# Layer with a block-masked weight and gated low-rank terms on 8 cores: which operand stays in the PE array, and what is loaded first

### What does this kernel compute?

```python
x = L0_attn_data                      # 8 x 2048 x 4096, float32
xn = (x - mean(x)) / sqrt(var(x) + 1e-5)          # over the last axis
# attn: 32 x 32 blocks of the weight are kept where the mask has a nonzero
bm = mask.reshape(128, 32, 128, 32).sum(axis=(1, 3)) > 0
w = (weight.reshape(128, 32, 128, 32) * bm[:, None, :, None]).reshape(4096, 4096)
attn = einsum('bsk,nk->bsn', xn, w) + bias
# ffn: dense W, and 8 experts of rank 16, mixed by a softmax of q.k per expert
result = einsum('bsi,oi->bso', xn, W) + b
q, k = (xn @ Wq.T), (xn @ Wk.T)       # each reshaped to 8 experts x 32
g = softmax((q * k).sum(-1) / sqrt(32))            # over the 8 experts
h = einsum('bsi,eri->bser', xn, A)
out = x + attn + result + einsum('bse,bser,eor->bso', g, h, Bm)
```

### What was edited?

- The main products swap their operands: a 128 x 128 block of weights is held, and 512 tokens of xn are streamed. An output tile is 128 columns by 512 tokens, and four token groups use a sub-chunk of 128 columns. A unit is still 1 MB of the two weights and 512 KB of mask, but now covers a quarter of the contraction for 128 columns instead of a sixteenth for 512. XN is laid out in groups of 512 tokens.
- The main stage starts with four output tiles abreast, which share the four units of one sub-chunk; after that it takes one output tile after another. Masks 0 to 7 are summed before it, and mask u + 12 is loaded ahead of unit u. VectorE mixes 8 units ahead of TensorE and empties a bank 4 tiles late.
- The bias is now one value per partition, added in the same VectorE instruction that empties the bank; the additions on GpSimd and the broadcast loads of the bias go away. There are 9 residual buffers instead of 7.
- In the first stage pieces 0 to 19 of x (five tiles) are loaded without a hold. The first three wqk pieces are issued once piece 16 of x has landed, piece 20 of x waits for wqk piece 4, and piece 24 for the first half of A. The five tiles then go through the wqk pieces together.

```diff
--- before.py
+++ after.py
...
-NCH = 8
 NJ = 16
+NS = 32
+NU = 4 * NS
+NOUT = 4 * NS
+NHALF = NU // 8
 NSTG = 6
-NXR = 7
+NXS = 2
+NLENT = 24
 NXR2 = 4
-NLENT = 16
+NXR = 9
 RING = 20
 EPS = 1e-5
 ISQ32 = float(1.0 / np.sqrt(32.0))
...
+FIRST_MASKS = 8
+MASK_LEAD = 12
+MIX_LEAD = 8
+EVAC_LAG = 4
+AHEAD = 5
+
+
+MASKS_BEHIND = [0, 0, 0, 0, 0, 0, 0, 1, 1, 1, 1, 1, 1, 1, 1, 0]
+HELD_BACK = {20: "qw4", 24: "hw0"}
+HALVED = 2
+SUMS_IN = [0, 0, 0, 0, 0, 0, 0, 0, 1, 1, 1, 1, 1, 1, 1, 1]
 ON_POOL = [2, 3, 2, 3, 3, 3, 3, 3, 3, 3, 3, 2, 3, 3, 3, 2]
 ON_ACT = [2, 2, 2, 2, 2, 2, 2, 2, 2, 1, 2, 2, 2, 2, 2, 1]
-STAIR = [(0, 0, 4), (1, 0, 4), (0, 4, 5), (1, 4, 5), (0, 5, 7), (1, 5, 7), (2, 0, 7), (3, 0, 7), (0, 7, 8), (1, 7, 8), (2, 7, 8), (3, 7, 8)]
-JOINED_BEFORE = {(0, 0): [0], (1, 0): [1], (0, 6): [2], (1, 6): [3], (3, 3): [4], (0, 7): [5], (4, 4): [6], (5, 5): [7], (6, 3): [8], (7, 3): [9], (8, 4): [10], (9, 4): [11], (10, 3): [12], (11, 5): [13], (12, 5): [14], (13, 7): [15]}
-H_PARTS_BEHIND = [0, 0, 0, 1, 2, 1, 0, 1, 1, 1, 0, 1, 0, 0, 0, 0]
-Q_STEP = [5, 6, 7, 8, 9, 9, 10, 11, 12, 13, 14]
-V_STEP = [6, 7, 8, 9, 10, 11, 12, 13, 14, 15]
+STAIR = [(ti, p, p + 1) for p in range(4) for ti in range(4)] + [(4, 0, 4)] + [(ti, p, p + 1) for p in range(4, 8) for ti in range(5)]
+JOINED_BEFORE = {(0, 0): [0, 1, 2, 3], (0, 2): [4], (0, 6): [5], (6, 3): [7], (7, 2): [8], (8, 3): [9], (9, 2): [10], (10, 2): [11], (11, 2): [12], (12, 2): [13], (13, 1): [14], (14, 0): [15]}
+JOINED_BEFORE_H = {2: [6]}
+H_PARTS_BEHIND = [0, 0, 0, 0, 0, 4, 0, 0, 1, 1, 1, 1, 1, 1, 0, 0]
+Q_BEHIND = {5: [0, 1, 2, 3, 4], 8: [5], 9: [6], 10: [7], 11: [8], 12: [9], 13: [10], 14: [11]}
+V_STEP = [6, 6, 6, 6, 6, 9, 10, 11, 12, 13, 14, 15]
...
+def masks_at(u):
+
+    if u < 4:
+        return range(0)
+    first = FIRST_MASKS if u == 4 else u + MASK_LEAD
+    return range(first, min(u + MASK_LEAD + 1, NU))
...
+    for u in range(NU):
+        for m in masks_at(u):
+            put(("m", m), "v_mask", m + 1)
+        put(("w", u), "v_mix", u + 1)
+        put(("W", u), "v_mix", u + 1)
...
-    xn_words = XN.ap().rearrange("p (t j k) -> p t j k", t=NT, j=NJ)
-    xn = XN.ap().bitcast(BF16).rearrange("p (t j k two) -> p t j two k", t=NT, j=NJ, two=2)
+    xn_words = XN.ap().rearrange("p (g j k) -> p g j k", g=4, j=NJ)
+    xn = XN.ap().bitcast(BF16).rearrange("p (g j k two) -> p g j two k", g=4, j=NJ, two=2)
...
+        if b < NSTG + NXS:
+            return XR2.ap()[:, (b - NSTG) * 1024:(b - NSTG + 1) * 1024]
+        at = lent_group(b) * 8192 + (b - NSTG - NXS) % 8 * 1024
...
                     if s in HELD_BACK:
-                        sync.wait_ge(S["qw%d" % HELD_BACK[s]], 16)
+                        sync.wait_ge(S[HELD_BACK[s]], 16)
...
+            for u in range(NU):
+                for m in masks_at(u):
+                    load(("m", m), mask_d[m].bitcast(F32))
+                load(("w", u), wa_d[u])
+                load(("W", u), wf_d[u])
...
+            for r in range(3):
                 squares(r)
                 normalise(r)
+            g.wait_ge(S["st%d" % SLOT["x", 16]], 16)
+            for i in range(3):
+                qk_load(i)
+            squares(3)
+            normalise(3)
+            for i in range(3, 6):
+                qk_load(i)
+            squares(4)
+            normalise(4)
+            g.wait_ge(S["st%d" % SLOT["x", 22]], 16 * USE["x", 22])
+            for i in range(6, 8):
+                qk_load(i)
             for i in range(0, 2):
                 wh_load(i)
-            for r in range(4, 6):
+            for r in range(5, 8):
                 squares(r)
                 normalise(r)
             halve_mask(0)
-            squares(6)
-            normalise(6)
+            squares(8)
+            normalise(8)
             halve_mask(1)
-            squares(7)
-            normalise(7)
-            halve_mask(2)
-            for r in range(8, 16):
+            for r in range(9, 16):
                 squares(r)
                 normalise(r)
-            g.wait_ge(S["v_x"], NSUB)
-            bias_load(0)
+            g.wait_ge(S["c_ld"], 48)
+            g.tensor_tensor(BIAS.ap()[:, 2 * NS:3 * NS], BIAS.ap()[:, 0:NS],
+                            BIAS.ap()[:, NS:2 * NS], op=ALU.add).then_inc(S["g_bias"], 1)
             g.wait_ge(S["v_post"], NT)
             bmt_load(0)
             g.wait_ge(S["v_wx"], 1)
-            bias_load(1)
             bmt_load(1)
...
+            for c in range(2, 8):
+                g.wait_ge(S["p_acc"], 16 * (c - 1))
+                bmt_load(c)
...
+            a.wait_ge(S["v_mix"], 4)
+            for j in range(NXR2):
+                res_load(j)
...
+            def mix(u):
+                for m in masks_at(u):
+                    mask_sum(m)
+                if u and u % 8 == 0:
+                    blocks_on(u // 8)
+                mask_w(u)
+                add_w(u)
 
             def evac(j):
                 v.wait_ge(S["p_acc"], j + 1)
-                v.wait_ge(S["g_xb"], j + 1)
-                v.tensor_tensor(xres(j), bank(j % 7), xres(j), op=ALU.add)\
-                    .then_inc(S["v_ev"], 1)
+                v.wait_ge(S["xr%d" % (j % NXR)], 16 * (j // NXR + 1))
+                if j == 0:
+                    v.wait_ge(S["g_bias"], 1)
+                v.scalar_tensor_tensor(xres(j), out_bank(j), bias_of(j // 4), xres(j),
+                                       op0=ALU.add, op1=ALU.add).then_inc(S["v_ev"], 1)
...
             m = 0
             for r in range(NT):
-                if 1 <= r <= 3:
+                if 1 <= r <= AHEAD + 1:
                     turn(r - 1)
+                if r == AHEAD + 1:
+                    for ti in range(AHEAD):
+                        scores(ti)
                 moments(r)
-                if r > 3:
+                if r > AHEAD + 1:
                     turn(r - 1)
-                for ti in range(len(V_STEP)):
+                for ti in range(AHEAD, len(V_STEP)):
                     if V_STEP[ti] == r:
                         scores(ti)
                 for _ in range(SUMS_IN[r]):
-                    mask_sum(0, m)
+                    mask_sum(m)
                     m += 1
                 factors(r)
...
+            blocks_on(0)
             scores(12)
             scores(13)
...
+            mask_w(0)
+            add_w(0)
+            mask_w(1)
+            add_w(1)
             scores(14)
-            mix(0, 2)
+            mask_w(2)
+            add_w(2)
             scores(15)
-            mix(0, 3)
...
+            mask_w(3)
+            add_w(3)
...
+            mix(4)
             gate_h(0)
-            mix(0, 10)
-            mix(0, 11)
+            mix(5)
             gate_h(1)
...
+            mix(6)
+            mix(7)
+            for step in range(NOUT + EVAC_LAG):
+                if step >= EVAC_LAG:
+                    evac(step - EVAC_LAG)
+                if step + MIX_LEAD < NU:
+                    mix(step + MIX_LEAD)
...
-                        mm = t.matmul(bank(ti % 5), xn[:, ti, j, two, :], wc[:, j, two, :],
+                        at = ti % 4 * 128
+                        mm = t.matmul(bank(ti % 5), xn[:, ti // 4, j, two, at:at + 128],
+                                      wc[:, j, two, :],
...
+                    mm = t.matmul(h_bank(gi), wh[:, q, :], xn[:, gi, q // 2, q % 2, :],
...
+            def main(j, v):
+
+                u = 4 * (j // 4) + v
+                if j % 4 == 0:
+                    t.wait_ge(S["v_mix"], u + 1)
+                for jj in range(4):
+                    for two in range(2):
+                        at = (u % RING) * 1024 + two * 512 + jj * 128
+                        mm = t.matmul(out_bank(j), WR.ap()[:, at:at + 128],
+                                      xn[:, j % 4, 4 * v + jj, two, :],
+                                      start=(v == 0 and jj == 0 and two == 0), stop=False)
+                if j % 4 == 3:
+                    mm.then_inc(S["p_free"], 1)
 
             def low_rank(j):
-                c, ti = divmod(j, NT)
-                if ti == 0:
+                s, g = divmod(j, 4)
+                c = s // 4
+                if j % 16 == 0:
                     t.wait_ge(S["bt%d" % (c % 2)], 16 * (c // 2 + 1))
                 if j == 0:
                     t.wait_ge(S["v_wh"], 2)
-                t.matmul(bank(j % 7), WH.ap()[:, ti * 128:(ti + 1) * 128], bmt_c(c),
+                t.matmul(out_bank(j), bmt_c(c)[:, s % 4 * 128:s % 4 * 128 + 128],
+                         WH.ap()[:, g * 512:(g + 1) * 512],
...
+            for v in range(4):
+                for j in range(4):
+                    if v == 0:
+                        t.wait_ge(S["v_post"], j + 12)
+                    main(j, v)
+                    if (v, j) == (0, 3):
+                        turn_w(0)
+                    if (v, j) == (1, 1):
+                        turn_w(1)
+                    if (v, j) == (3, 1):
+                        blocks(1)
```

(152 more changed lines are left out.)

185 lines of the change are left out of this document (36 added, 149 removed).

### What does the profiler show before the change?

How to read it: one execution, slowest core, us unless ns; L and a number is a source line. 1 busy time by engine, 2 the same in 40 slices (tenths; PEclk the granted TensorE clock), 3 DMA queues, 4 the chain that set the end, 5 groups by cost and what they waited for, 6 DMA issues and landing times.

```text
span 1135.1 us, 14864 instructions; the slowest of 8 cores (1125.4 to 1135.1 us)
## 1 busy us (share of the span) xinstructions
PE 1071.8 (94%) x4920; PEld 483.3 (43%) x4920; DVE 696.0 (61%) x773; ACT 106.4 (9%) x196; POOL 270.3 (24%) x248
## 2 busy tenths in 40 slices
PE   0579999989999999999999999999999999999998
PEld 0234444434444444444444444444444444444443
DVE  2366987877777558655865586548654865485001
ACT  3465671000000000000000000000000000000000
POOL 2245441030222121212221122121221221222110
PEclk9879999999999999999999999999999999999999
DMA  9999769999999989997999799978997999885222
GB/s 239 240 292 330 259 203 275 280 291 324 327 318 332 314 285 305 297 338 269 295 307 340 260 299 319 330 258 296 308 324 281 286 323 309 292 285 197 74 74 74
DMA packets 106267, 313.59 MB, mean 276 GB/s; under 512 B 12112, under 2 KB 13264, under 8 KB 106192
## 3 DMA queue, kind: packets, MB, share of 16 engines
q1 hardware_dynamic: 64800, 234.98, 62.5%
q10 hardware_dynamic: 37008, 67.19, 17.2%
q0 software_dynamic: 4384, 10.49, 5.8%
HBM read 285.34 MB, written 33.55 MB: 281 GB/s over the span
## 4 chain that ended last, share of the span: by engine, by line
PE 73%; DMA 14%; DVE 6%; issue 3%; POOL 2%; ACT 1%; SPq 0%; DVEq 0%; ACTq 0%; POOLq 0%
PE PS L775 67%; DMA STG<-wf 6%; DMA STG<-mask 3%; PE PS L727 3%; PE PS L785 2%; DVE STG L590 2%; POOL R L343 1%; DMA XN<-xs 1%; DMA STG<-xs 1%; DMA WR<-wqk 1%; DVE WR L603 1%; DVE MS L573 1%; DVE XN L548 1%; DMA STG<-wa 1%; PE PS L745 0%
## 5 line engine op out<-in xcount | busy, mean ns | idle before, releaser
L775 PE MATMUL PS<-WR,XN 128*128 128x512 bf16 x4096 | 909.3, 379 | 9.1 <-DVE WR L603 6.6
L775 PEld LDWEIGHTS PS<-WR,XN 128*128 128x128 bf16 x4096 | 400.5, 98 | 494.6 <-issue 15.8
L603 DVE TENSOR_TENSOR WR<-STG 128x1024 bf16<-128x1024 f32 x128 | 185.8, 1451 | 37.3 <-DMA STG<-wf 25.4
L413 POOL TENSOR_TENSOR XR<-XR,R 128x512 f32<-128x512 f32 x74 | 106.4, 1455 | 364.8 <-DMA XR<-xr 364.8
L590 DVE TENSOR_TENSOR STG<-STG,BME 128x1024 f32<-128x1024 f32 x128 | 172.1, 1345 | 21.3 <-DMA STG<-wa 20.0
L573 DVE TENSOR_REDUCE MS<-STG 128x16 bf16<-128x1024 int32 (+1 forms) x122 | 144.9, 1208 | 58.2 <-DMA STG<-mask 57.7
L413 POOL TENSOR_TENSOR R<-R 128x512 f32<-128x512 f32 x54 | 80.6, 1493 | 272.9 <-DMA R<-xr 272.9
L610 DVE TENSOR_TENSOR XR<-PS,XR 128x512 f32<-128x512 f32 x74 | 50.9, 689 | 146.3 <-PE PS L785 146.0
L727 PE MATMUL PS<-WR,XN 128*128 128x512 bf16 x512 | 124.5, 403 | 13.3 <-DVE XN L548 11.8
L610 DVE TENSOR_TENSOR R<-PS,R 128x512 f32<-128x512 f32 x54 | 37.1, 687 | 97.5 <-PE PS L785 97.5
L727 PEld LDWEIGHTS PS<-WR,XN 128*128 128x128 bf16 x512 | 52.6, 105 | 78.0 <-issue 27.2
(11 more groups left out here) (53 smaller groups left out, 235.4 us busy)
## 6 DMA issues: line engine op xcount, KB each, us to landing
STG<-wa SPq DMA_DIRECT2D x128, 512.0 KB, 7.3
STG<-wf SPq DMA_DIRECT2D x128, 512.0 KB, 8.6
STG<-mask SPq DMA_DIRECT2D x122, 512.0 KB, 11.2
XN<-xs SPq DMA_DIRECT2D x38, 512.0 KB, 15.3
XR<-xr ACTq DMA_DIRECT2D x74, 256.0 KB, 8.7
out<-XR ACTq DMA_DIRECT2D x74, 256.0 KB, 7.4
R<-xr ACTq DMA_DIRECT2D x54, 256.0 KB, 7.7
out<-R ACTq DMA_DIRECT2D x54, 256.0 KB, 7.0
```

The lines of the kernel that those rows point to most:

```text
L413: g.tensor_tensor(xres(j), xres(j), bias_c(c), op=ALU.add)\
L603: v.tensor_tensor(WR.ap()[:, (u % RING) * 1024:(u % RING + 1) * 1024], stage(("w", c, j)), stage(("W", c, j)), op=ALU.add)\
L775: return t.matmul(bank(j % 7), xn[:, ti, u % NJ, two, :], wc[:, u % RING, two, :], start=(u % NJ == 0 and two == 0), stop=False)
```

### What were the times without the change?

| what | value |
|---|---|
| time, median of 3 runs | 1138.18 us (1137.77 to 1139.48) |
| profiled execution, slowest core's span | 1135.1 us |
| spans of the 8 cores | 1125.4 to 1135.1 us |
| PE busy | 1071.8 us, 94% of the span |
| DVE, POOL, ACT busy | 696.0, 270.3, 106.4 us |
| DMA moved | 313.59 MB, mean 276 GB/s |
| first product of the query/key stage | 27.91 us |
| first product of the main stage | 202.79 us |

### What was expected?

TensorE was taken to set the time, with 909 us of main work staying and only idle time able to move. From 1138 us, 11 us (main stage) and 6 us (first stage) came off: 1121 us, range 1112 to 1134.

### Did it help?

Slower: a run takes 6.1% more time than it did.

The kernel after takes 1207.59 us (median of 4 runs, 1205.38 to 1211.22) against 1137.97 us for the kernel before on the same chip: a ratio of 1.0614, 95% interval 1.0593 to 1.0636. It is 70 us slower; 17 us faster was forecast. In the profiled execution the slowest core's span is 1207.6 us, 72.5 us longer than before.

A forecast was written before the change was run, and what follows sets the result against it.

The forecast's parts named there:

- the products of A, which already hold weights and stream xn, run at the same pace: 40 in 9.19 us: Main stage: A's products keep the main products' pace of 0.2153 us each, so the operand swap as such changes nothing.
- a gain of 6 us: First stage: despite a later first product, the main stage starts at 197 instead of 202.79 us.
- The start of PE: First stage: first wqk piece, so the first product, near 44 us, 16 us later than the 27.91 of before.
- 144 us of work, 2 us of slow clock and 7 us of waits: First stage: what PE still has from its first product near 44 us until the main stage starts at 197.
- the 238 GB/s that the prediction took for x: First stage: DMA rate at which the first 17 pieces of x, 8.9 MB, land near 37 us.
- a gain of 11 us: Main stage: about 19 us of idle time shrink to a loss of 8 us.
- a unit now feeds 6.9 us of products: Start of main stage: a unit feeds four tiles with 32 products, where 14 products or 3.0 us were fed before.
- masks 8 to 19 were due in the first 30 us: Start of main stage: these masks and units 4 to 7 are still due then, so 8 us of loss stay.
- the additions of the bias on GpSimd: Bias additions leaving GpSimd, 1455 ns each, are off the path; no gain expected.
- the tail after the last product stays: End of the kernel, after the main products: no change expected.
- The strongest way to the other side: Main stage starts near 208, first weights and masks late, a 22 us loss: 1146 us; slower overall given 0.08.

### Why was the prediction wrong?

**The main cause: the streamed operand is now read with a step of two elements.** xn lies in SBUF as pairs of bf16 values that belong to two different products, so the 512 tokens of one product are every second value; before, xn was the held operand and the streamed weights were adjacent. A product with the step takes 0.2256 us, one without 0.2156, at a granted clock of 1.00 (2.4 GHz) and with no idle time in both. That is 0.32 us per output tile and 41 us of the 70. With the swap kept and only the read made contiguous, the kernel fell from 1.0614 to 1.0225 times the kernel before, and its products to 0.2156 us each; with the kernel before made to stream its weights with that step, its products went to 0.225 to 0.227 us, and it took 1176.4 us, in the one run that counts, against 1145.1 us on that chip. (Both runs mix values of two products and so compute other sums; counts, bytes and waits are the same.) So it is the step and not which operand is held. Nor is it traffic: the last output tile, with the DMA at a share of 0.10, has the same pace. The Trainium skill, page "SBUF — State Buffer", section "Door 1: The DMA port swizzle", says that accesses that fall into the same 16-byte line keep full bandwidth and that bf16 can be strided by up to 8 for free; here a step of 2, four values to a line, cost 4.6%, and the measurement decides.

**The step of the prediction that failed first** is "the products of A, which already hold weights and stream xn, run at the same pace: 40 in 9.19 us". The row said the opposite. 9.19 us over 40 is 0.230 us, against the 0.2153 that the prediction had just taken for the main products; from start to start it is (202.79 - 193.75) / 40 = 0.226. The one row that had the operands the new way round showed the 5%, and over 4096 products 0.010 us each is 41 us. The choice of row was right, and the division was not done.

**The first stage: a gain of 6 us was forecast, and it lost 23** (the main stage began at 225.85 instead of 202.79 us). The start of PE was forecast well: the first query/key product at 44 us, and it came at 47.6, 19.7 us later than before. This was to be made up behind it: 144 us of work, 2 us of slow clock and 7 us of waits are 153 us up to the main stage, where 175 had passed before. It took 178. These are the stretches before and after (length, busy us and count of PE, PEld, DVE, ACT, POOL; granted clock, DMA share, GB/s):

```profile
27.91:202.79 174.88, 154.02 (x672) 68.16 (x672) 121.90 (x254) 93.78 (x177) 63.68 (x82) 0.92 0.89 266
47.60:225.85 178.25, 154.16 (x653) 67.81 (x666) 100.63 (x212) 77.78 (x146) 56.02 (x73) 0.94 0.71 204
```

PE was busy for 154 us in both, so the terms for work and slow clock together were 8 us short; and it stood idle for 24 us, not less than the 21 of before, where 7 were forecast. The waits are the larger miss. PE's queue also holds the small products that join the statistics of each token tile, and no tile can be normalised before its join. Statistics were ahead of the old kernel up to tile 4 (joined at 57.4 us against 73.3); then the joins of tiles 5 and 6 stood in PE's order behind the five tiles' products and came at 76.5 and 101.5 us (80.6 and 92.5 before). The joins stayed 15 to 17 us behind those of before from tile 9 to tile 12 and fell 26 us behind by tile 15 (199.3 against 173.4 us), and PE waited seven times, up to 4.1 us and 17.2 us in all, for a normalised tile. With the first stage of before put back alone, the main stage started at 204.12 us and the kernel took 1.0374 instead of 1.0614 times the kernel before. Letting x flow without the two holds changed nothing (226.44 us, 1.0583 times), although the DMA share from 40 to 60 us rose from 0.84 to 1.03; with the joins of tiles 5 and 6 inside the block of five tiles as well, and the later ones where the old kernel had them, the main stage started at 211.69 us. So the order of the joins is shown as the cause of 14.8 us, earlier and later joins together. The remaining 7.6 us stay open; the last three rounds of statistics still took 11 to 12.5 us each there, against 9 before.

**The query/key weights (wqk) were not the brake.** With x held, their loads were alone on the DMA queues from 50 to 60 us, and the trace shows 142 GB/s:

```profile
50.00:60.00 10.00, 9.95 (x40) 4.37 (x40) 4.52 (x12) 4.35 (x9) 3.70 (x7) 1.00 0.93 142
q0 software_dynamic: 394, 1.42, 93.3%
```

These loads read float32 and write bf16, and the trace counts what is written: 512 KB for a piece of 1 MB. By an estimate from that they read 284 GB/s, which is no less than the 238 GB/s that the prediction took for x. By the page "DMA: Bandwidth & Descriptors" of the Trainium skill, section "SWDGE vs HWDGE vs iDMA", a conversion of type in a transfer can only be issued from GpSimd; all conversions here are issued there. That PE waited little for these weights fits: 2.6 us behind its first product.

**The start of the main stage: a gain of 11 us was forecast, and it lost 8.** That a unit now feeds 6.9 us of products was right for the weights, and the first four units were never waited for. But the order of VectorE puts the sums of masks 8 to 16 ahead of unit 4, and the gating of the low-rank terms behind unit 4; PE's second set of transposes stands ahead of the rest of its first four tiles and waited 14.1 us for that, and the block products that need masks up to 23 waited 6.1 us, with the DMA at 323 GB/s and a share of 1.01. The prediction saw that masks 8 to 19 were due in the first 30 us and kept 8 us for it; the loss was 26 us in all (978 us for 128 x 7.44), against 18 before (929 for 128 x 7.12), and 20.4 and 11.5 us of these are waits. The rest fits products at a lower granted clock, which was 0.88 up to 300 us after and 0.94 from 240 to 300 us before. These waits came in every run with the new main stage, 13.3 and 6.5 us with the old first stage. That the order of VectorE's work is their cause is read from the kernel and the traces; whether another place of the transposes or of the masks would save them was not tried.

**What was right:** the additions of the bias on GpSimd were given no share in the time, and the three terms found leave none for their removal, though no run put them back alone; and the tail after the last product stays (3.6 us before, 3.7 after).

Together: 41 + 23 + 8 us are the 72 us between the two spans. The strongest way to the other side that the prediction named, a late first stage and a late first sub-chunk, did come, and was given 1146 us; the pace of the products, the largest term, was in no case that it weighed.

### What carries over to other kernels?

Before swapping the held and the streamed operand of a product, look at the layout of what will be streamed: one with a step, even of two bf16 values, is paid for on every product, and a layout with the even and odd halves apart should avoid it. (Reading without the step did; a kernel that writes xn in that layout was not built, and what writing it costs is not known.) Take the pace of the new form from a row of the old profile that already has it, from start to start and by division, and multiply by the count before anything else. When products of several tiles are put into one block on an in-order engine, look for the small instructions behind the block on which the rounds of other engines hang.

### What did the runs show of the hardware that was not expected?

- A 128x512 bf16 product whose streamed operand has a step of two elements (4 bytes) follows the last after 0.2256 us, with a contiguous one after 0.2156 us, in both kernels and for both tensors. On the held side a step of two costs nothing that shows. Weight loads of the main products in four kernels, in this order: before (held with a step, streamed without), after (held without, streamed with), after with the contiguous read (neither), before with the step in the streamed weights (both):

```profile
L775 PEld LDWEIGHTS PS<-WR,XN 128*128 128x128 bf16 x4096 | 400.5, 98 | 494.6 <-issue 15.8
L757 PEld LDWEIGHTS PS<-XN,WR 128*128 128x128 bf16 x4096 | 391.2, 96 | 531.6 <-issue 3.3
L758 PEld LDWEIGHTS PS<-XN,WR 128*128 128x128 bf16 x4096 | 401.1, 98 | 484.1 <-issue 5.5
L776 PEld LDWEIGHTS PS<-WR,XN 128*128 128x128 bf16 x4096 | 393.6, 96 | 538.0 <-issue 12.1
```

The 98 and 96 ns go with what is streamed, not with what is held, and the pace is 6.90 us for 32 products in the first and the third alike.
- Loads of 1 MB of float32 that are written as bf16, alone on the queues, wrote 142 GB/s at a DMA share of 0.93, by estimate 284 GB/s read; in the busiest stretch, 100 to 120 us of the kernel after, the traffic reached 333 GB/s at a share of 1.00. The trace counts a converting load by the bytes written: the eight pieces wqk and two wh of 1 MB each and nothing else make up 5.24 MB of queue q0 up to 226 us.
- VectorE's two instructions that mask and add the weights took 1345 and 1451 ns in mean in the kernel before, 1414 and 1408 ns in that kernel with the step, and 1219 and 1225 ns after, where GpSimd no longer adds the bias. One that ran beside an addition of GpSimd took 2.10 us (at 634.87 us of the kernel before), its neighbours 1.23. It did not show in the time, as VectorE was not what PE waited for in the middle of the main stage.
